# Eight PSUM banks shared out anew in a kernel of attention and routed experts

## The edit

Banks 0 to 3 become four single banks for scores and pieces. Banks 4, 5 and 6 become three single banks for maxima: every max product has its own wait, its own bank and its own `reduce` over 512 columns. So VectorE runs four reductions of 512 columns in a unit instead of two of 1024, and `split_max` first joins the two halves (`larger`, one more small instruction). `turn_out`, and the routing's products, take one of the three single banks; the two products `ranks` go into one bank side by side.

`items_of(u)` replaces `steps_of(u)`. A unit without a piece keeps its order. A unit with a piece gets the order `MIXED`, in which a piece is cut into four parts (half h of the rows, part f of the hidden size) that alternate with the other products. In "rows", part 1 also carries the transpositions.

```
+PLAIN = (("max", 0, 0), ("score", 1, 0), ("max", 0, 1), ("score", 1, 1), ("max", 1, 0), ("score", 0, 0), ("max", 1, 1), ("score", 0, 1))
+MIXED = (("max", 0, 0), ("score", 1, 0), ("piece", 0, 0), ("score", 1, 1), ("piece", 0, 1), ("max", 1, 0),
+         ("max", 0, 1), ("piece", 1, 0), ("score", 0, 0), ("piece", 1, 1), ("score", 0, 1), ("max", 1, 1))
+LAST = (("score", 1, 0), ("score", 0, 0), ("score", 1, 1), ("score", 0, 1))
...
-    last = {bank: (bank - 3, None) for bank in range(3)}
+    last = {bank: (bank - 4, None) for bank in range(4)}
...
         def x_bank(i):
-            return 3 + 2 * (i % 2) if i <= last_max else 3
+            return 4 + i % 3 if i <= last_max else 4
...
-            def reduce(x, h):
-                i = X_NO["max", x, h]
+            def reduce(x, h, k):
+                i = X_NO["max", x, h, k]
...
-                dve.tensor_reduce(maxima[:, p % 2, qt, h:h + 1], ps[:, x_bank(i):x_bank(i) + 2, :].rearrange("p a k -> p (a k)"), AX.X, ALU.max,
-                                  negate=True).then_inc(x_read, 1)
+                dve.tensor_reduce(maxima[:, p % 2, qt, h, k:k + 1], ps[:, x_bank(i), :], AX.X, ALU.max, negate=True).then_inc(x_read, 1)
...
+                dve.tensor_tensor(larger[:, s], maxima[:, s, :, :, 0], maxima[:, s, :, :, 1], ALU.min).then_inc(m_step, 1)
+                dve.wait_ge(m_step, 2 * p + 1)
...
-                elif i >= 2:
-                    pe.wait_ge(x_read, i - 1)
+                elif i >= 3:
+                    pe.wait_ge(x_read, i - 2)
...
-            def expert_half(job, c, h):
+            def expert_part(job, c, h, part):
...
+                if (h, part) == (1, 0):
                     pe.wait_ge(half_done, HALF_NO[job, c] + 1)
...
+                    if kind == "max":
+                        find_max(u + LX, a, b)
+                    if kind == "score":
+                        score(u, a, b)
+                    if kind == "piece":
+                        expert_part(*EXPERT_AT[u], a, b)
```

More of the change, by code:

```diff
@@ L83, with items_of @@
 LAST_S = U - LX
+def items_of(u):
+    items = MIXED if u in EXPERT_AT else LAST if u >= LAST_S else PLAIN
+    return [i for i in items if not (i[0] == "score" and not 0 <= u < U) and not (i[0] == "max" and u >= LAST_S)]
 def numbers():
@@ L96, in numbers @@
     for u in UNITS:
-        for n in range(4):
+        for n, (kind, a, b) in enumerate(items_of(u)):
             for job in CHUNK_AT.get((u, n), ()):
@@ L100, in numbers @@
                     plain(job)
[L101 to L112, removed]
+            if kind == "score":
+                plain(("score", u, a, b))
+            if kind == "max":
+                x_no["max", u + LX, a, b] = len(x_no)
+            if kind == "piece" and (a, b) == (0, 0):
+                opened.append(EXPERT_AT[u])
+            if kind == "piece" and (a, b) == (1, 1):
+                filled.append(EXPERT_AT[u])
         if u in EXPERT_AT:
@@ L128, in numbers @@
     read_no = {job: n for n, job in enumerate(read)}
-    last = {bank: (bank - 3, None) for bank in range(3)}
+    last = {bank: (bank - 4, None) for bank in range(4)}
     bank_of, freed_by = {}, {}
     for job in opened:
-        if job == ("score", LAST_S, LAST_STEPS[0][2], LAST_STEPS[0][3]):
+        if job == ("score", LAST_S) + LAST[0][1:]:
             newest = max(when for when, _ in last.values())
-            last.update({bank: (newest + bank / 8, "maxima") for bank in (4, 5, 6)})
+            last.update({bank: (newest + bank / 8, "maxima") for bank in (5, 6)})
         bank_of[job] = min(last, key=lambda bank: last[bank][0])
@@ L195, in build @@
         recip = sb("recip", [P, 2, TPC, 4])
-        maxima = sb("maxima", [P, 2, KT, 2])
+        maxima = sb("maxima", [P, 2, KT, 2, 2])
+        larger = sb("larger", [P, 2, KT, 2])
         m_parts = sb("m_parts", [P, 2, 2, 2, KT])
@@ L237, in build @@
         out_t = out.rearrange("b (m p) e -> p (b m) e", p=P)
+        last_max = max(n for job, n in X_NO.items() if job[0] == "max")
         def x_bank(i):
[L240 to L242 removed]
+            return 4 + i % 3 if i <= last_max else 4
         x_in, proj_in, small_in, wo_in = sems("x_in", B), sem("proj_in"), sem("small_in"), sem("wo_in")
@@ L655, in _ @@
                     gate_exp()
-                for n, (_, _, h, q) in enumerate(steps_of(u)):
+                for n, (kind, h, q) in enumerate(items_of(u)):
                     for job in CHUNK_AT.get((u, n), ()):
                         take_chunk_job(*job)
-                    if 0 <= u < U:
+                    if kind == "score":
                         weights(u, h, q)
@@ L922, in _ @@
                 if 0 <= u + LX < U:
-                    for h in range(2):
-                        reduce(u + LX, h)
+                    for kind, h, k in items_of(u):
+                        if kind == "max":
+                            reduce(u + LX, h, k)
                     if (u + LX) % KT == KT - 1:
@@ L1074, in find_max @@
                     pe.wait_ge(pads_ready, 4 * NQ + 2 * max(p - NQ + 1, 0))
[L1075 to L1081, removed]
+                bank = x_room(X_NO["max", x, h, k])
+                pe.matmul(ps[:, bank, :], t[r, 0, qt * P:(qt + 1) * P], t[r, 1, k * CH:(k + 1) * CH],
+                          start=True, stop=True).then_inc(x_filled, 1)
             def weigh(v):
@@ L1109, in turn_out @@
                 mm.then_inc(x_filled, 1)
-            def expert_half(job, c, h):
+            def expert_part(job, c, h, part):
                 r = slice(64 * h, 64 * h + 64)
[L1113 to L1116, removed]
+                if (h, part) == (0, 0):
+                    s_room(job, c)
+                if (h, part) == (1, 0):
                     pe.wait_ge(half_done, HALF_NO[job, c] + 1)
+                bank = BANK_OF[job, c]
+                mm = None
                 if job == "rows":
@@ L1120, in expert_half @@
                         t, s = c - 2, c % 2
-                        if h == 0:
+                        if (h, part) == (0, 0):
                             pe.wait_ge(dn_in[s], 16 * (t // 2 + 1))
                             pe.wait_ge(hid_ready, t + 1)
[L1124 to L1127, removed]
+                        mm = pe.matmul(ps[:, bank, P:P + E], hid[r, s, part * P:(part + 1) * P], dn_w[r, s, part, :],
+                                       start=(h == 0 and part == 0), stop=(h == 1 and part == 1 and c >= TILES))
+                    if c < TILES and part == 1:
                         if h == 0:
@@ L1133, in expert_half @@
                     s, a = c % 2, ("gate", "up").index(job)
-                    if h == 0:
+                    if (h, part) == (0, 0):
                         pe.wait_ge(gu_in[s], 32 * (c // 2 + 1))
                         pe.wait_ge(s_read, s_taken("rows", c))
[L1137 to L1140, removed]
+                    mm = pe.matmul(ps[:, bank, part * P:(part + 1) * P], gu_w[r, s, a, part * P:(part + 1) * P], xg_T[r, s, :],
+                                   start=(h == 0 and part == 0), stop=(h == 1 and part == 1))
+                if part == 1:
+                    mm.then_inc(half_done if h == 0 else s_filled, 1)
             def turn_attn(b, a):
```

24 lines of the change are left out of this document (10 added, 14 removed).

## What the kernel has to compute

```
q, k, v = xn@Wq+bq, xn@Wk+bk, xn@Wv+bv         # 16 heads of 8 features
attn    = softmax(q k^T / sqrt(8)) v @ Wo + bo
top2    = the two largest of 8 router logits; g = sigmoid, the two scaled to sum 1
ffn     = sum over the two experts of  g_e * (silu(xn@Wg_e) * (xn@Wu_e)) @ Wd_e     # hidden size 256
out     = x + attn + ffn
```

## Where the time went without the edit

| what | value |
|---|---|
| median of three runs | 952.06 us |
| the profiled execution | 947.52 us, its span 945.8 us |
| TensorE matmul busy (PE) | 896.3 us, 95% |
| VectorE busy (DVE) | 711.2 us, 75% |
| ScalarE busy (ACT) | 712.3 us, 75% |
| GpSimd busy (POOL) | 478.9 us, 51% |

### Its profile

The page is one execution under the profiler, slowest core; times in us unless marked ns, Lnnn a source line. Parts: engine busy times, 40 slices in busy tenths (PEclk is TensorE's granted clock), DMA queues, the critical chain, the costliest instruction groups (busy, mean ns, idle before and its releaser), DMA issues.

```text
span 945.8 us, 19820 instructions
## 1 busy us (share of the span) xinstructions
PE 896.3 (95%) x6773; PEld 515.2 (54%) x6773; DVE 711.2 (75%) x837; ACT 712.3 (75%) x1525; POOL 478.9 (51%) x678
## 2 busy tenths in 40 slices
PE   8997767999999999999999999999999999999997
PEld 7654222455555655555555655555555655565542
DVE  7479999777777677777777677777777777777744
ACT  2643546688788888788888888887888888888886
POOL 7141080226556556566565546565665655655430
PEclk9996889999999999999999999999999999999999
DMA  6765130223323233333332233333322333332216
GB/s 180 157 223 170 49 70 23 66 55 75 80 66 65 66 79 80 80 76 79 67 72 66 65 86 76 84 74 76 71 67 70 78 74 81 77 83 52 50 16 178
DMA packets 86196, 78.01 MB, mean 82 GB/s; under 512 B 11416, under 2 KB 75680, under 8 KB 86064
## 3 DMA queue, kind: packets, MB, share of 16 engines
q1 hardware_dynamic: 72416, 66.49, 25.5%
q0 software_dynamic: 12672, 9.59, 7.8%
q10 hardware_dynamic: 1008, 0.66, 0.3%
HBM read 56.65 MB, written 21.69 MB: 83 GB/s over the span
## 4 chain that ended last, share of the span: by engine, by line
PE 70%; DVE 14%; ACT 12%; issue 4%; DMA 0%; ACTq 0%; DVEq 0%
PE ps L1095 23%; PE ps L1066 15%; PE ps L1078 14%; ACT probs L586 9%; DVE maxima L872 6%; PE ps L1138 6%; PE ps L1125 4%; PE ps L1130 2%; PE ps L1108 2%; PE ps L977 1%; DVE attn L895 1%; DVE xnT L854 1%; DVE recip L890 1%; PE ps L1153 1%; DVE stage L845 1%
## 5 line engine op out<-in xcount | busy, mean ns | idle before, releaser
L872 DVE TENSOR_REDUCE maxima<-ps 128x1 f32<-128x1024 f32 x512 | 603.2, 1218 | 176.3 <-PE ps L1078 175.6
L586 ACT ACTIVATE probs<-ps 128x512 f32<-128x512 f32 x1024 | 560.3, 600 | 166.6 <-PE ps L1066 164.6
L1066 PE MATMUL ps<-qk 64*128 64x512 f32 x1024 | 426.7, 473 | 8.7 <-ACT probs L586 2.0
L1078 PE MATMUL ps<-qk 64*128 64x512 f32 x1024 | 336.2, 438 | 24.6 <-DVE maxima L872 22.1
L1078 PEld LDWEIGHTS ps<-qk 64*128 64x128 f32 x1024 | 168.6, 188 | 226.0 <-DVE maxima L872 162.8
L1095 PE MATMUL ps<-probs,v_all 128*9 128x512 f32 x2048 | 270.6, 601 | 1.7 <-ACT o_sb L592 1.1
L481 POOL DMA_INDIRECT acc<-result,idx x72 | 119.3, 1656 | 161.5 <-issue 152.4
L1066 PEld LDWEIGHTS ps<-qk 64*128 64x128 f32 x1024 | 168.8, 186 | 51.7 <-ACT probs L586 46.6
L1138 PE MATMUL ps<-xg_T,gu_w 64*128 64x128 f32 x1152 | 190.8, 286 | 0.0
L1138 PEld LDWEIGHTS ps<-xg_T,gu_w 64*128 64x128 f32 x1152 | 156.9, 186 | 5.4 <-ACT y_acc L651 0.5
L467 POOL TENSOR_TENSOR gxu<-gu 128x256 f32<-128x256 f32 x72 | 53.0, 735 | 107.3 <-ACT gu L627 106.8
(11 more groups left out here) (149 smaller groups left out, 602.0 us busy)
## 6 DMA issues: line engine op xcount, KB each, us to landing
gu_w<-L_ffn_w_gate SPq DMA_DIRECT2D x72, 128.0 KB, 2.1
gu_w<-L_ffn_w_up SPq DMA_DIRECT2D x72, 128.0 KB, 2.1
dn_w<-L_ffn_w_down SPq DMA_DIRECT2D x72, 128.0 KB, 2.2
qk<-q_parts SPq DMA_DIRECT2D x126, 64.0 KB
qk<-k_parts SPq DMA_DIRECT2D x126, 64.0 KB
k_parts<-stage SPq DMA_DIRECT2D x23, 256.0 KB, 3.4
q_parts<-stage SPq DMA_DIRECT2D x16, 256.0 KB, 3.4
rows<-x_sb SPq DMA_DIRECT2D x1, 2112.0 KB, 10.7
```

The costliest lines, as they stand in the source:

```text
L586: act.activation(probs[:, u % NPB, q, h, :], ps[:, BANK_OF[job], :], ACT.Exp).then_inc(s_read, 1)
L872: dve.tensor_reduce(maxima[:, p % 2, qt, h:h + 1], ps[:, x_bank(i):x_bank(i) + 2, :].rearrange("p a k -> p (a k)"), AX.X, ALU.max, negate= ...
L1066: pe.matmul(ps[:, bank, :], t[r, 1, kt * P:(kt + 1) * P], t[r, 0, q * CH:(q + 1) * CH], start=True, stop=True).then_inc(s_filled, 1)
L1078: mm = pe.matmul(ps[:, x_bank(i) + k, :], t[r, 0, qt * P:(qt + 1) * P], t[r, 1, k * CH:(k + 1) * CH], start=True, stop=True)
```

## A guess before measuring

VectorE was taken to bound 61.5 to 163.6 us, neither VectorE nor ScalarE the stage with pieces, where units wait on exponentials through shared banks. -40 - 3 + 4 = -39, so 952 - 39 = 913 us; own range 900 to 926, wider 885 to 942.

## Timing with the edit

Run time went down by 3.9%.

The changed kernel takes 914.7 us (median; 912.5 to 917.0) against 952.05 (949.2 to 952.2): ratio 0.961, interval 0.958 to 0.965. I forecast 913. The profiled execution took 912.47 us, its span 910.7.

What follows compares the result with a forecast made beforehand.

Steps and rivals of the forecast that it cites:

- Units with a piece: 217 units, u = 28 to 244: gate and up from 3.14 to 2.85, rows 3.18 to 3.21; -40 us.
- The layout: Predicted start times in units with a piece: gate and up half 1 at 1.01, max 11 at 1.55, `weigh` at 1.88.
- Pair end: At `turn_out`, max 10's .51 wait for `divide` mostly goes: .1 for each of 27 pairs, -3 us, from 0 to -4.
- Two reductions become four: VectorE, where it is the bound: four reductions take 2.4 instead of 2.26, plus `split_max`; +4 us, from 1 to 12.
- Plain units: Plain units up to 188.9 us: unit goes from 2.66 to 2.70, counted as nothing.
- The end and the projections: Fourth bank in projections up to 61.5 us: 0, between -2 and 0; the end without maxima: 0.
- The check on the stage: Stage with pieces before the change: unit times, turning maxima, `turn_out`, stalls and batches explain 718 of 721 us.
- VectorE as the bound: Rival: four reductions at .68 make VectorE the bound, units with a piece 3.05; 941 us, chance .17.
- The cheaper halves: Rival: order around `half_done` hides wholly, units with a piece take 2.66, rows .33 more; 870 us, chance .13.
- The handshake: Rival: each half max holds VectorE for .85, unit 3.65; 1085 us, chance .09; decides from .73 a half.
- The banks falling otherwise: Rival: score 00 still waits on score 10, no gain, +4; 950 to 956 us, chance .06.

Runs made afterwards that it cites:

- the two kernels with doubled products: Changed kernel with, in gate and up units, the first part of half 0 issued twice: 948.5 us; or max 01 issued twice: 916.3 us.

## Afterwards

### Why the prediction was right

I took the distances between successive `weigh` in the whole timelines and grouped them by what lies between: 144 gate and up, 73 rows, 27 of all these with a `turn_out`.

- *Units with a piece, -40.* The layout held to a hundredth or two at half 1, 1.00 (1.01 forecast), and at `weigh`, 1.87 (1.88). Between them two misses cancel, which is luck: max 11 is at 1.47 (1.55: I had put .11 behind the last record of half 1, and it is .03), and `weigh` follows it by .40, not by .33. Gate and up went from 3.14 to 2.85, as forecast: 144 × .29 = -41.8. Rows went from 3.18 to 3.24, .03 above the forecast 3.21: 73 × .06 = +4.4. Together -37.4. That the chain through half 0 sets it is shown by the two kernels with doubled products, and that score 00 and 01 had been held by the banks by the kernel with the order alone.
- *Pair end, -3.* It was mis-sized, outside my bounds. I had put .15 of stall on every `turn_out`. A unit with one was longer than another of its kind by .71 in gate and up (18 times) but by 1.01 in rows (9 times); now by .58 and .59. That is -(18 × .13 + 9 × .42) = -6.1, and the kernel with the order alone has nearly all of it: the order does it, not the banks. With the -37.4 that is -43.5 of the stage's -45.6; the other 2 us are rounding, a few rows units shorter than the median, and the units at the end of a batch. A rows unit of before, in the timeline:

```profile
477.73 0.66 PE L1108 MATMUL ps<-ident,o_sb 128*128 128x128 f32 x4
479.12 0.18 PEld L1078 LDWEIGHTS ps<-qk 64*128 64x128 f32 x1 [0.51 <-DVE attn L895]
479.22 0.57 PE L1125 MATMUL ps<-dn_w,hid 64*128 64x128 f32 x3
```

And of after:

```profile
469.68 0.66 PE L1108 MATMUL ps<-ident,o_sb 128*128 128x128 f32 x4
470.61 0.27 PE L1125 MATMUL ps<-dn_w,hid 64*128 64x128 f32 x1
```

Max 10, waiting for `divide`, stood ahead of the piece and held back the long chain of the rows: 1.49 from `turn_out` to the piece, .93 now. I had read the .51 of the earlier trace rows as mostly hidden.
- *Two reductions become four, +4.* The step came out: four in 2.48 with a record of .68, so (2.48 - .68) / 3 = .60 each, and +4.0 for the instructions by the kernel that has them alone. By the Trainium skill ("VectorE: DVE Perf Modes", the terms and "Side-by-side: where the cycles go") four would have taken an estimated 2.79; the trace doesn't agree, as 2.48 says that part of the fixed cost overlaps. What failed is that I priced only VectorE's work and took it to be fed as before. Three half banks let it wait, some 4 us more: +8.7 to u = 28 instead of +4, which is mis-sized by half, though inside my bounds of 1 to 12.
- *Plain units: nothing.* 2.69 between two `weigh` in the timeline (180.01, 182.70), 2.70 forecast: right.
- *The end and the projections: 0.* -0.1 at the end; the first max came 1.9 later in this profile, but it scatters between 33.5 and 37.3 from kernel to kernel.

So 914.7 is near 913 by luck in part, because errors of both signs nearly cancel: the pieces' stage gave -45.6, not -43, the way to the first piece +8.7, not +4. The forecast for the profiled execution, 908.5, was 4 below its 912.47; 1.9 of that is the late first max. The median came nearer because the profiled execution of before lay 4.5 below its median and that of after only 2.2: -35 between the profiled executions, -37 between the medians. The check on the stage was a little too good as well: its last unit ends at 912.1 and not at 909.9, so the 718 us are of 723.3.

The rivals: VectorE as the bound fell, as the pieces' stage holds it busy for 574 of 678 us and max 11 doesn't wait for it. (The list of waits has loads of max products standing "until DVE maxima" there, 136 times, .86 on the mean; before the change, 137 times. In the timeline all of these are a unit's first max, right behind `weigh`; none is max 11.) The cheaper halves fell with the kernel that doubles half 0. The handshake (.73 and more a half) fell at .60. The banks falling otherwise is what the order alone shows: 950.6.

### What to carry to other kernels

Banks and order are one decision: lay out each unit's products with the bank each gets and the event that frees it, since either edit alone gained nothing here (+5 and 0 us in the stage with pieces, -46 together). Where a unit is a chain through one accumulating bank, its length is read from that chain and not from the engine's busy share: .22 of work ahead of the wait costs .22 a unit, .23 beside it next to nothing. When buffers are halved, price both the extra instructions and the smaller stock that the consumer can draw on, in the stage where the consumer is the bound.

### What the runs showed of the hardware

- In the routing's stage the granted clock is .81 of full speed on the mean (.85 before), between 1.2 and 2.4 GHz, with TensorE busy for 77 of 107 us. The same `weigh` took 1.90 us at 148.60 and 1.05 at 152.76. I hadn't expected it to count where VectorE is the bound. The waits and the table of stretches above say that it may, but no run changes the clock alone.
- TensorE's busy share says little about its room: at 677.68 of 677.90 us it took another .23 in each of 144 units for 1.6 us in all (916.3 against 914.7, which the intervals don't tell from nothing).
